# Forward substitution inside four tokens of a recurrence, regrouped into pairs, with two weights combined beforehand

**Profiler page.** How to read it: one execution, slowest core, us unless ns; L and a number is a source line. 1 busy time by engine, 2 the same in 40 slices (tenths; PEclk the granted TensorE clock), 3 DMA queues, 4 the chain that set the end, 5 groups by cost and what they waited for, 6 DMA issues and landing times.

```text
span 2049.5 us, 19295 instructions
## 1 busy us (share of the span) xinstructions
PE 1508.6 (74%) x4898; PEld 907.1 (44%) x4902; DVE 1411.1 (69%) x2980; ACT 762.7 (37%) x1829; POOL 736.0 (36%) x1213
## 2 busy tenths in 40 slices
PE   6757877787778777787688777877787777627744
PEld 2235555653345555452455556533455554402222
DVE  5877677528577677458676775285776774589977
ACT  4623322246413323256233233464223223456533
POOL 0355355103155355103553551031553551016513
PEclk9879989899888989899798898998889898859977
DMA  3100000012000000021000000110000000200000
GB/s 124 39 13 1 1 1 0 1 41 62 20 1 1 1 1 0 1 72 40 12 1 1 0 1 1 41 62 21 0 1 0 1 1 0 77 0 0 0 0 21
DMA packets 11579, 34.06 MB, mean 17 GB/s; under 512 B 1864, under 2 KB 5328, under 8 KB 10448
## 3 DMA queue, kind: packets, MB, share of 16 engines
q1 hardware_dynamic: 11472, 32.84, 4.8%
HBM read 31.78 MB, written 1.05 MB: 16 GB/s over the span
## 4 chain that ended last, share of the span: by engine, by line
DVE 40%; PE 39%; issue 11%; ACT 7%; DMA 1%; POOL 1%; DVEq 0%; SPq 0%; POOLq 0%; ACTq 0%
PE psum L490 9%; DVE V L827 8%; PE psum L431 7%; DVE PD L904 4%; DVE W L908 3%; DVE m_h L1520 3%; PE psum L612 3%; PE psum L409 3%; PE psum L384 2%; PE psum L593 2%; DVE V L1008 2%; PE psum L456 2%; DVE psum L1515 2%; DVE RP L955 2%; DVE W L897 2%
## 5 line engine op out<-in xcount | busy, mean ns | idle before, releaser
L431 PE MATMUL psum<-KQ,K 128*128 128x256 f32 x640 | 295.2, 580 | 5.5 <-ACT scr L702 2.2
L827 DVE SCALAR_TENSOR_TENSOR V<-V,vec 128x512 f32<-128x512 f32 x288 | 241.4, 847 | 70.0 <-ACT V L675 62.9
L384 PE MATMUL psum<-xT,wall 128*128 128x512 f32 x512 | 248.0, 631 | 27.6 <-ACT A L662 17.2
L490 PE MATMUL psum<-scr,VT 128*128 128x128 f32 (+3 forms) x768 | 209.8, 388 | 78.5 <-issue 37.9
L955 DVE TENSOR_TENSOR RP<-RP,psum 128x128 f32<-128x128 f32 (+3 forms) x312 | 114.7, 404 | 140.5 <-PE psum L490 138.5
L431 PEld LDWEIGHTS psum<-KQ,K 128*128 128x128 f32 x640 | 164.2, 284 | 85.5 <-ACT scr L702 32.0
L490 PEld LDWEIGHTS psum<-scr,VT 128*128 128x128 f32 x768 | 131.8, 224 | 139.0 <-issue 91.9
L456 PE MATMUL psum<-cst,V 128*128 128x128 f32 x320 | 90.3, 314 | 112.7 <-DVE V L1008 58.8
L384 PEld LDWEIGHTS psum<-xT,wall 128*128 128x128 f32 x512 | 101.1, 202 | 159.4 <-issue 101.9
L713 ACT COPY VT<-psum 128x128 f32<-128x128 f32 x320 | 78.8, 270 | 242.2 <-PE psum L456 241.7
L1135 POOL TENSOR_TENSOR scr<-K,KQ 128x192 f32<-128x192 f32 (+2 forms) x192 | 118.8, 645 | 74.3 <-PE psum L409 38.2
(11 more groups left out here) (223 smaller groups left out, 3140.3 us busy)
## 6 DMA issues: line engine op xcount, KB each, us to landing
wall<-in_wall SPq DMA_DIRECT2D x32, 512.0 KB, 3.6
wall<-in_wg SPq DMA_DIRECT2D x4, 1024.0 KB, 4.8
wall<-in_wo SPq DMA_DIRECT2D x4, 1024.0 KB, 4.7
x<-in_x SPq DMA_DIRECT2D x1, 1024.0 KB, 6.0
V<-in_xT SPq DMA_DIRECT2D x1, 1024.0 KB, 7.8
f_w<-in_w1T SPq DMA_DIRECT2D x1, 1024.0 KB, 5.3
f_w<-in_w2T SPq DMA_DIRECT2D x1, 1024.0 KB, 7.4
f_w<-in_w3T SPq DMA_DIRECT2D x1, 1024.0 KB, 9.9
```

Source lines behind the costliest of these rows:

```text
L384: mm = pe.matmul(PJ[j % 4][:, :], wall[:, hl % HALF, mat, kt, :], xc[:, kt, :], start=(kt == 0), stop=(kt == KT - 1))
L431: pe.matmul(out, kk, qq, start=True, stop=True).then_inc(q["gram_done"], 1)
L490: pe.matmul(out, VT[:, s % RV, :], rhs, start=True, stop=True, skip_group_check=True)\
L827: ins = dve.scalar_tensor_tensor(out=cv[i % 2], in0=raw[i % 2][:, B * k:B * k + CW], scalar=vec[:, g, hl, TAPS * mat + k:TAPS * mat + k + ...
```

**Starting point.**

- median of 3 runs: 2046.53 us (2046.25 to 2051.34)
- the profiled execution: its own time, its span: 2051.3 us, 2049.5 us
- TensorE matmul busy: 1508.6 us (74%)
- VectorE (DVE) busy: 1411.1 us (69%), 2980 instructions
- ScalarE (ACT) busy: 762.7 us (37%)
- GpSimd (POOL) busy: 736.0 us (36%)
- granted TensorE clock, mean: 0.869 of full speed
- chain that ended last, by engine: DVE 40%, PE 39%, issue 11%, ACT 7%

**Task.**

```python
def step(St, inp):
    kt, qt, vt, at, bt = inp
    Sk = jnp.einsum('bhij,bhj->bhi', St, kt)
    err = Sk - vt
    Sn = at[..., None] * St - (bt[..., None] * err)[..., None] * kt[:, :, None, :]
    ot = jnp.einsum('bhij,bhj->bhi', Sn, qt)
    return (Sn, ot)
```

**Modification.** The nine slots of a quad in `GH` get another order, so that weights used together lie at even strides. A new function, `chain_keys`, runs on VectorE once for each block after `weigh_keys`, between it and `mask_block`: it multiplies the weights of tokens 0 and 1 on token 2 by the weight of token 2 on token 3, and adds the products to the weights of tokens 0 and 1 on token 3, for both quads in one product and one addition of 128 columns each. The substitution of a quad, before three products and three additions (of 96, 64 and 32 columns, a product and an addition each), becomes: one product and one addition of 64 columns (token 0 on 1, token 2 on 3), one product of 128 columns (tokens 0 and 1 on 2 and 3), and two additions of 64 columns. `GH` was already of this size.

```diff
@@ nearest (ScalarE)
-            act.copy(GH[:, n % 2, :, 0:3, :], GM[i % 2][:, 0:192].rearrange("p (x t b) -> p x t b", x=2, b=NB))\
+            act.copy(GH[:, n % 2, :, 0:9:4, :], GM[i % 2][:, 0:192].rearrange("p (x t b) -> p x t b", x=2, b=NB))\
                .then_inc(q["gh_act"], 1)
@@ weigh_keys (VectorE)
-            dve.tensor_tensor(gh[:, :, 3:5, :], gk[:, 192:320].rearrange("p (x t b) -> p x t b", x=2, b=NB),
+            dve.tensor_tensor(gh[:, :, 2:6:3, :], gk[:, 192:320].rearrange("p (x t b) -> p x t b", x=2, b=NB),
                               A[:, 8 * n:8 * n + 8, :].rearrange("p (x t) b -> p x t b", x=2)[:, :, 1:3, :], ALU.mult)
-            dve.tensor_tensor(gh[:, :, 6, :], gk[:, 320:384].rearrange("p (x b) -> p x b", x=2),
+            dve.tensor_tensor(gh[:, :, 3, :], gk[:, 320:384].rearrange("p (x b) -> p x b", x=2),
                               A12[:, :, :], ALU.mult).then_inc(q["gram_key"], 1)
+
+        def chain_keys(n):
+
+            wait("gram_key", n + 1)
+            gh = GH[:, n % 2]
+            two = tmp[:, :].rearrange("p (x k b) -> p x k b", x=2, b=NB)
+            last = free(gh[:, 0, 8, 0:1], 0, [[9 * NB, 2], [0, 2], [1, NB]])
+            step(dve.tensor_tensor(two, gh[:, :, 2:6:2, :], last, ALU.mult))
+            done()
+            step(dve.tensor_tensor(gh[:, :, 3:7:2, :], gh[:, :, 3:7:2, :], two, ALU.add))
@@ solve4
             if x == 0:
+                done()
                 if n >= 2:
                     wait("out_done", n - 1)
...
             wait("gram_key", n + 1)
-            for u in range(3):
-                k = 3 - u
-                step(dve.tensor_tensor(tmp[:, 0:k * NB].rearrange("p (k b) -> p k b", b=NB), GH[:, r2, x, u:u + 3 * k - 2:3, :],
-                                       W[:, t + u:t + u + 1, :].broadcast_to([P, k, NB]), ALU.mult))
-                done()
-                rest = flat(W[:, t + u + 1:t + 4, :])
-                step(dve.tensor_tensor(rest, rest, tmp[:, 0:k * NB], ALU.add))
+            done()
+            gh = GH[:, r2, x]
+            two = tmp[:, 0:2 * NB].rearrange("p (k b) -> p k b", b=NB)
+            step(dve.tensor_tensor(two, gh[:, 0:9:8, :], W[:, t:t + 3:2, :], ALU.mult))
+            done()
+            step(dve.tensor_tensor(W[:, t + 1:t + 4:2, :], W[:, t + 1:t + 4:2, :], two, ALU.add))
+            done()
+            step(dve.tensor_tensor(tmp[:, :].rearrange("p (s k b) -> p s k b", s=2, b=NB),
+                                   gh[:, 2:6, :].rearrange("p (s k) b -> p s k b", s=2),
+                                   free(W[:, t:t + 1, :], 0, [[NB, 2], [0, 2], [1, NB]]), ALU.mult))
+            done()
+            rest = flat(W[:, t + 2:t + 4, :])
+            for i in range(2):
+                step(dve.tensor_tensor(rest, rest, tmp[:, 2 * i * NB:2 * (i + 1) * NB], ALU.add))
                 done()
@@ dve_round
         weigh_keys(0)
+        chain_keys(0)
         mask_block(0)
...
                 weigh_keys(n + 1)
+                chain_keys(n + 1)
                 mask_block(n + 1)
```

**Forecast.** It took a dependent chain between VectorE and TensorE as the bound. Two thirds of 26 to 46 us saved gives 17 to 31, less about 3 us for combining and some lost to waits: 20 us net, 2027 us, between 2012 and 2042.

**Outcome.** New time over old: 1.0028, so close to no change.

The changed kernel takes 2055.65 us (median of 22 runs, 2047.01 to 2065.98) against 2050.97 us before (median of 22 runs, 2046.25 to 2055.54). The ratio is 1.0028, with a 95% interval of 1.0016 to 1.0040: about 5 us slower, not 20 us faster. The execution that was profiled took 2050.58 us (span 2048.8), which is among the changed kernel's quicker ones: its span is 0.7 us shorter than that of before, where the medians are 5 us apart. So the two spans are not to be compared; the rows show where time moved, not how much of the 5 us each change makes.

What follows compares the result with a forecast made beforehand.

Steps and rivals of the forecast that it cites:

- The bound: Where the change acts, a chain of dependent steps passing between VectorE and TensorE; the substitution's products and additions lie on it.
- The saving per quad: Substitution on VectorE: 1.90 us falls to 1.54 us a quad, counted as 0.2 to 0.36 us for possibly remaining contention.
- pricing the new operations at the mean durations of old ones: New quad on VectorE: product of 64 columns 0.294 us, additions 0.236 each, product of 128 columns 0.372, gaps 0.034.
- Two thirds of the saving reaching the end: Of 26 to 46 us saved in the quads, 17 to 31 us would leave the kernel's time.
- that loss: At L889 VectorE waits 45.3 us for the merge; there a shorter first quad only lengthens the wait.
- That the combining nearly vanishes: Two new operations per block, at most 0.81 us, fit VectorE's 0.88 us idle before the first take.
- the heads of the four rounds: First blocks of the four rounds, where the combining is not hidden: about 3 us in all.
- The way to end slower: Combining delays the takes: 64 times 0.81 us is 52 us against 26 saved, about 2065 us; chance of slower 0.08.

**Why the prediction was wrong.**

**The main cause.** The combining of weights, two new VectorE operations in each of 64 blocks, was forecast to vanish in idle time, and it does not. Left out of the changed kernel it gives back 11.3 us (2046.28 us); added to the kernel before it costs 12.7 us (2065.40 us). That eats the whole gain of the regrouped quad, which alone is 10.9 us (2040.78 us, with the combining and a doubled wait out). The doubled wait in front of each quad then makes the kernel slower: with it alone taken out the kernel took 2050.39 us, 6.8 us less, level with before. (The differences go by the ratios to the kernel before, which took 2050.97 us beside the changed kernel and 2051.89 us beside these four; each is known to 3 or 4 us.) The sum is -10.9 for the quad, about +11 for the combining and +5 to +7 for the wait: the 5 us that were measured.

**The bound was read rightly.** The substitution lies on a chain that passes between VectorE and TensorE; shortening it alone does shorten the kernel.

**The saving per quad was mis-sized: 0.2 to 0.36 us forecast, 0.09 measured** (1.90 to 1.81 us), or 0.146 without the doubled wait. Two steps failed.

The first is pricing the new operations at the mean durations of old ones. The forecast took 0.236 us for an addition of 64 columns, a mean over instructions that stood late in the quad; the new additions of the same shape took 0.308 and 0.296 us. An undisturbed quad shows what an operation saves. This is VectorE's timeline in the kernel before:

```profile
221.06 0.26 DVE L904 TENSOR_TENSOR PD<-scr,W 128x96 f32<-128x96 f32 x1
221.35 0.26 DVE L908 TENSOR_TENSOR W<-W,PD 128x96 f32<-128x96 f32 x1
221.64 0.23 DVE L904 TENSOR_TENSOR PD<-scr,W 128x64 f32<-128x64 f32 x1
221.91 0.22 DVE L908 TENSOR_TENSOR W<-W,PD 128x64 f32<-128x64 f32 x1
222.16 0.19 DVE L904 TENSOR_TENSOR PD<-scr,W 128x32 f32<-128x32 f32 x1
222.39 0.19 DVE L908 TENSOR_TENSOR W<-W,PD 128x32 f32<-128x32 f32 x1
```

With the gap in front, it takes 1.55 us. The shortest quads are 1.55 us before (67 of the 128 lie within 0.01 us of that), 1.46 changed, and 1.36 with the doubled wait out: one operation is worth 0.19 us. What the mean has on top is 1.905 - 1.550 = 0.355 us before and 1.814 - 1.458 = 0.356 us in the changed kernel, the same with six operations as with five; in the two kernels without the doubled wait it is 0.40 and 0.41 us, even more. It comes with GpSimd's work: a product of the old quad (L904) during which a GpSimd instruction ran took 0.436 us on the mean (139 of them), one without 0.221 (245). That work was not changed, and its price did not leave with the operation. No run changed GpSimd's work, so that it is the cause is read from the overlap. The Trainium skill, page SBUF — State Buffer, section "SBUF: two separate sides", says why the two can meet: a VectorE operation with two SBUF inputs and a GpSimd operation that reads SBUF share a pair of ports, which the one that starts first holds for its whole instruction. The traces agree in that the operations stretch where they overlap; which port it is, no run here shows.

The second is the line of the diff that was not priced: the added `done()`, a wait for VectorE's own last operation, after the wait for the weights. In the trace of the changed kernel a separate wait instruction then stands in front of each of the 128 first products; it ended 0.06 to 0.09 us after the addition before, and only then came the product's own wait. The gap rose from 0.034 to 0.133 us, 12.7 us over 128 quads, and fell to 0.034 again when the line was taken out. Before, that separate wait was for the weights alone and was over 0.18 us or more before the addition ended. The Trainium skill, page VectorE: DVE Perf Modes, section "Rules for kernel authors", advises to minimize the number of operations, not of semaphores. The trace agrees on the operations (0.19 us for one), but a second wait is not free here: 0.099 us, half an operation.

**Two thirds of the saving reaching the end** was near, and a little high. With the quad alone, 18.7 us left VectorE (1.905 to 1.759 us, 128 times) and 10.9 us the time, 58%. Where the chain goes by TensorE a shorter quad makes a longer wait: TensorE's share of the chain rose from 39% to 42%. The forecast named that loss, without a number.

**That the combining nearly vanishes** was the step that turned the sign. The forecast set a price of at most 0.81 us against a slack of 0.88 us read in one block, and counted as hidden what just fitted; only the heads of the four rounds, where there is no slack, were put at 3 us, and they did grow by 2.5 to 3.1 us. Measured, the combining takes 0.895 us on the mean, and in the very block from which the slack was read 1.22 us, since the same stretching hits these operations too. Where the slack was 0.88 us, in the sixteen blocks ending at tokens 24, 56, 88 and 120, the first take came 1.90 us after the block's end instead of 1.55 in most rounds, 4.7 us in all. The size of the slack alone does not tell: in seven other blocks it was 0.86 us, and there the two operations took 0.70 to 0.76 us, and in six of the seven the take came no later.

The rest of the 11 us does not come from a slack that was used up. In the other blocks VectorE still waited for TensorE, whose result came later: by 3.7 us in all against the kernel without the combining, by 4.3 us against the kernel before. Each of these blocks whose first take came over 0.2 us later had a lower granted clock of TensorE there. Whether the combining is what moved the clock in these blocks, and how, was not tested. Of the 11.3 us this places 2.5 (heads) + 4.7 + 3.7 = 10.9 us, in single profiled executions that differ by some us from run to run.

The way to end slower that the forecast gave was the right one, but at 2065 us too large: it counted the whole price as exposed. (Its sum does not give its time either: 52 less 26 us added to 2047 is 2073 us; only two thirds of that difference, which it does not say, would be near 2065.)

**What to carry to other kernels.**

Price new operations at their undisturbed durations and leave contention where it is: it belongs to the other engine's work and does not go with the operation that is taken out. Work moved into idle time is hidden only where the slack holds its stretched price, so compare the two block by block, not a total with a total nor one block with a mean: here 0.86 us of slack hid operations that ran undisturbed in 0.70 us, and 0.88 us did not hide the same operations at 1.22 us. Count every wait that the diff adds on the chain; one redundant wait cost as much as half of an operation saved.

**What the runs showed of the hardware that was not expected.**

A change on VectorE moved TensorE's granted clock: 0.867 on the mean of the runs before, 0.858 changed, 0.860 without the doubled wait, 0.862 without the combining, 0.864 without both, 0.857 with the combining added to the old quad. One place shows what that does. In the block that ends at token 72, third round, TensorE's queries (L438) ran at full clock before and at half, 1.2 GHz, after (busy time in two stretches, the kernel before first; the third number from the end is the granted clock as a share of 2.4 GHz):

```profile
1141.20:1142.60 1.40, 1.40 (x8) 1.03 (x6) 0.52 (x3) 0.37 (x1) 0.00 (x0) 1.00 0.00 0
```

```profile
1137.50:1140.00 2.50, 2.50 (x7) 1.52 (x6) 0.83 (x3) 0.37 (x1) 0.00 (x0) 0.50 0.00 0
```

The four matmuls of the queries took 1.24 us before and 2.34 us after, and the first take of this block came 4.25 us after the block's end instead of 2.68, though VectorE had run out of work 2.93 us before it (timelines of VectorE, before first):

```profile
1143.74 0.49 DVE L955 TENSOR_TENSOR RP<-RP,psum 128x128 f32<-128x128 f32 x2 [2.02 <-PE psum L490]
```

```profile
1141.30 0.49 DVE L973 TENSOR_TENSOR RP<-RP,psum 128x128 f32<-128x128 f32 x2 [2.93 <-PE psum L490]
```

In both kernels the clock had just fallen after a stretch in which TensorE waited for VectorE (busy 1.03 of 3.50 us before, 1.64 of 4.80 us changed); it stayed low for 3.4 us before and for 6.8 us after. Over the four rounds, the takes of this block came 4.8 us later, half of the 9 us by which the stretch before the first takes grew. Why the clock came back later was not tried.
